# A gated cross-attention and expert block: projections as native fp32 products instead of three split ones

## The chip, the core and the metric

The kernel runs on one core of a Trainium2 chip. The metric is the device time of one execution in microseconds. A core has five engines that run side by side and meet at semaphores: TensorE (PE) multiplies matrices, VectorE (DVE) and ScalarE (ACT) work on tiles and read PE's results out of PSUM, GpSimd (POOL) works on tiles in SBUF, SyncE (SP) issues most transfers. Each engine works through its own program in order.

## The reference

For 128 sequences of 64 tokens with 128 features (8192 tokens) and a context of 96 features:

```python
def _L0_xattn_ref(x, context, g_x, b_x, g_c, b_c, Wq, Wk, Wv, Wo):   # H = 16 heads of DH = 64
    xn = layer_norm(x, g_x, b_x)
    cn = layer_norm(context, g_c, b_c)
    q = (xn @ Wq).reshape(B, N, H, DH).transpose(0, 2, 1, 3)
    k = (cn @ Wk).reshape(B, M, H, DH).transpose(0, 2, 1, 3)
    v = (cn @ Wv).reshape(B, M, H, DH).transpose(0, 2, 1, 3)
    sim = jnp.einsum('bhid,bhjd->bhij', q, k) * scale
    attn = jax.nn.softmax(sim, axis=-1)
    out = jnp.einsum('bhij,bhjd->bhid', attn, v)
    return out.transpose(0, 2, 1, 3).reshape(B, N, INNER) @ Wo
...
x = x + jnp.tanh(g_xattn[0]) * _L0_xattn_ref(_layernorm(x, axis=-1), ctx_768, ...)
x = x + jnp.tanh(g_ffn[0]) * _L0_ffn_ref(_layernorm(x, axis=-1), ...)
```

`_L0_ffn_ref` routes each token to the best of 14 experts by `x @ router_w`, applies that expert's two products (128 to 256 to 128, with an exact gelu between) and weighs the result with the router's probability. Everything is float32.

## The kernel before, in words

**Tiling.** Two sequences are a pair (128 tokens), two pairs a group (256 tokens, `GT`). There are 32 groups and 64 pairs. One step of the program handles one pair's attention; steps with even k and odd k alternate, and an even and an odd step make up one group. Four steps (k = 0 to 3) are one trip; trips 2 to 13 are a loop, the others are written out (`run`). Within a step each engine's function `step(p)` fixes the order of its work by hand; `Plan` gives group and pair numbers with a lag, so that in one step different stages work on different groups.

**Stages of a group.** Statistics and means of the inputs (DVE `stats_in`, `means_in`, three groups ahead), inverse roots by Newton steps on POOL (`roots`), normalisation on ACT (`norm_in`), transposes to feature-major on PE (`prep`, two groups ahead) with scale and shift on DVE (`prep`, `xf` and `cf`). Then twelve jobs on PE, one group ahead: jobs 0 to 3 are Q, 4 and 7 to 9 are K, 5, 6, 10, 11 are V. A job fills one of two PSUM banks of 512 columns (`psJ`), and ACT copies it out to `QT`, `KT` or `V` (line 570); a job waits for the copy of the one before the last. For a pair: `scores` (64 x 64 products into `psS`), row maximum and subtraction on DVE, exponential on ACT (`expo`), row sums and reciprocal on DVE, scaling by the reciprocals on POOL (`normalise`). One step later `probs_T` transposes the probabilities in two halves, copied out by ACT (`probs_out`), two steps later `value_sums` multiplies them with V into `psO`. One group later `out_proj` applies Wo, ACT scales (`attn_out`), PE transposes back (`post_a`), DVE adds the residual; then the second normalisation, its transposes (`post_b`), the router, the ranks within each expert, and scattering of the rows to DRAM by expert (`send`). After all groups comes the expert stage (`ffn`), one tile of 128 rows at a time, whose products are native fp32 (lines 973 and 983).

**The split products.** Every projection operand is kept as two fp32r tiles, a rounded high half and the rest as a low half; a product is three fp32r products (high with high, high with low, low with high) summed in PSUM:

```python
def split3(outs, w_h, w_l, r_h, r_l):
    pe.matmul(outs, w_h, r_h, start=True, stop=False)
    pe.matmul(outs, w_h, r_l, start=False, stop=False)
    return pe.matmul(outs, w_l, r_h, start=False, stop=True)
```

The halves are made in these places: of the weights at the start by ACT (`high`, line 554) and DVE (`low`, line 1162); of the inputs by POOL in each odd step (`split_in`, lines 463 to 467); of the attention values by ACT (`values_high`, line 603) and DVE (`values_low`, line 1074), both from `psO`. The scores, the value sums, the router and the experts are plain fp32 products. Transposes are products with an identity, one record each.

Of the kernel before, what the change touches and what calls it, by code (L numbers as in the profile page):

```python
# [33 lines left out]
P = 128  # L34
# [12 lines left out]
def gated_block_kernel(nc, x, ctx768, g_xattn, g_ffn, g_x, b_x, g_c, b_c, Wq, Wk, Wv, Wo,  # L47
# [25 lines left out]
    with ExitStack() as stack:  # L73
# [10 lines left out]
        Wq_h, Wq_l = sb("Wq_h", [P, INNER], F32R), sb("Wq_l", [P, INNER], F32R)  # L84
        Wk_h, Wk_l = sb("Wk_h", [C, INNER], F32R), sb("Wk_l", [C, INNER], F32R)
        Wv_h, Wv_l = sb("Wv_h", [C, INNER], F32R), sb("Wv_l", [C, INNER], F32R)
        Wo_h, Wo_l = sb("Wo_h", [P, M8, D], F32R), sb("Wo_l", [P, M8, D], F32R)
# [32 lines left out]
        OT_h, OT_l = sb("OT_h", [P, M8, GT], F32R), sb("OT_l", [P, M8, GT], F32R)  # L120
# [42 lines left out]
        HALF = M8 * GT  # L163
        raw_q, raw_k = QTf[:, HALF:HALF + INNER], QTf[0:C, HALF + INNER:HALF + 2 * INNER]
        raw_v, raw_o = Vf[0:C, HALF:HALF + INNER], Vf[:, HALF + INNER:HALF + 2 * INNER]
# [19 lines left out]
        s_raw = [sem(f"s_raw{i}") for i in range(4)]  # L185
# [3 lines left out]
        s_wh, s_wl = sem("s_wh"), sem("s_wl")  # L189
# [8 lines left out]
        s_hi, s_lo = sem("s_hi"), sem("s_lo")  # L198
# [5 lines left out]
        s_pv, s_oh, s_ol = sem("s_pv"), sem("s_oh"), sem("s_ol")  # L204
# [102 lines left out]
        def _(sp):  # L307
# [6 lines left out]
            for i, (w, raw) in enumerate(((Wq, raw_q), (Wk, raw_k), (Wv, raw_v))):  # L314
                sp.dma_start(raw, w).then_inc(s_raw[i], 16)
            sp.dma_start(raw_o.rearrange("p (m d) -> p m d", m=M8),
                         Wo.rearrange("(m p) d -> p m d", p=P)).then_inc(s_raw[3], 16)
# [59 lines left out]
        def _(pool):  # L377
# [75 lines left out]
            def split_in(p):  # L453

                g = p.group(-2)
                if g is None:
                    return
                par = p.par()

                pool.wait_ge(s_xf, 2 * (p.g + 3))  # L460
                if not (p.fixed and p.g < 0):
                    pool.wait_ge(s_job, 12 * (p.g + 1))
                pool.tensor_tensor(XT_h[:, par, :], xf[:, :], zero1[:, :].to_broadcast([P, GT]), ALU.add).then_inc(s_hi, 1)
                pool.tensor_tensor(CT_h[:, par, :], cf[:, :], zero1[0:C, :].to_broadcast([C, GT]), ALU.add).then_inc(s_hi, 1)
                pool.wait_ge(s_hi, 2 * (p.g + 3))
                pool.tensor_tensor(XT_l[:, par, :], xf[:, :], XT_h[:, par, :], ALU.subtract).then_inc(s_lo, 1)
                pool.tensor_tensor(CT_l[:, par, :], cf[:, :], CT_h[:, par, :], ALU.subtract).then_inc(s_lo, 1)

# [57 lines left out]
            split_in(Plan(-1, 2))  # L526
# [18 lines left out]
        def _(act):  # L545
# [7 lines left out]
            def weight_high(i, dst, raw):  # L553
                act.activation(dst, raw, ACT.Copy).then_inc(s_wh, 1)

# [40 lines left out]
            def values_high(p):  # L596

                s = p.pair(2)
                if s is None:
                    return  # L600
                act.wait_ge(s_pv, p.s - 1)
                dst = OT_h[:, :, (p.k % 2) * P:(p.k % 2 + 1) * P].rearrange("p m (b q) -> p b m q", b=2)
                act.activation(dst, psO[:, :].rearrange("p (b m q) -> p b m q", b=2, m=M8), ACT.Copy).then_inc(s_oh, 1)  # L603
# [27 lines left out]
            def route_exp(p):  # L631
                if p.group(3) is None:
# [4 lines left out]
            highs = ((Wq_h[:, :], raw_q), (Wk_h[:, :], raw_k), (Wv_h[:, :], raw_v),  # L637
                     (Wo_h[:, :, :].rearrange("p m d -> p (m d)"), raw_o))

            def high(i):  # L640
                act.wait_ge(s_raw[i], 16)
                weight_high(i, *highs[i])

            def step(p):
                if p.odd:
                    job(p, 8)
                    norm_x2(p)
                    job(p, 9)
                    values_high(p)
                    probs_out(p, 0)  # L650
                    norm_T(p)
                    job(p, 10)
                    job(p, 11)
                    expo(p)
                    probs_out(p, 1)
                    attn_out(p)
                else:
                    norm_in(p)
                    values_high(p)
                    job(p, 0)  # L660
                    job(p, 1)
                    expo(p)
                    job(p, 2)
                    job(p, 3)
                    probs_out(p, 0)
                    job(p, 4)
                    job(p, 5)
                    route_exp(p)
                    job(p, 6)
                    probs_out(p, 1)  # L670
                    job(p, 7)
                    if p.fixed and p.s == 0:
                        high(3)
# [16 lines left out]
            high(0)  # L690
            act.wait_ge(s_xf, 1)
            act.activation(XT_h[:, 0, :], xf[:, :], ACT.Copy).then_inc(s_hi, 1)
            act.wait_ge(s_xf, 2)
            act.activation(CT_h[:, 0, :], cf[:, :], ACT.Copy).then_inc(s_hi, 1)
            high(1)
            high(2)
# [34 lines left out]
        def _(pe):  # L731
# [6 lines left out]
            def split3(outs, w_h, w_l, r_h, r_l):  # L738

                pe.matmul(outs, w_h, r_h, start=True, stop=False)  # L740
                pe.matmul(outs, w_h, r_l, start=False, stop=False)  # L741
                return pe.matmul(outs, w_l, r_h, start=False, stop=True)  # L742

# [13 lines left out]
            def job(p, n):  # L757
# [5 lines left out]
                if n == 0:  # L763

                    pe.wait_ge(s_lo, 2 * (p.g + 2))
# [3 lines left out]
                if n < 5 or 7 <= n <= 9:  # L769
                    w_h, w_l, r_h, r_l = (Wq_h, Wq_l, XT_h, XT_l) if n < 4 else (Wk_h, Wk_l, CT_h, CT_l)  # L770
                    m0 = 2 * n if n < 4 else 0 if n == 4 else 2 * (n - 6)
                    for i in range(2):
                        cols = slice((m0 + i) * P, (m0 + i + 1) * P)
                        last = split3(bank[:, GT * i:GT * i + GT], w_h[:, cols], w_l[:, cols], r_h[:, par, :], r_l[:, par, :])
                else:
                    pr, h = (0, n - 5) if n < 7 else (1, n - 10)
                    tok, cols = slice(pr * P, pr * P + P), slice(512 * h, 512 * h + 512)
                    last = split3(bank[:, :], CT_h[:, par, tok], CT_l[:, par, tok], Wv_h[:, cols], Wv_l[:, cols])
# [25 lines left out]
            def value_sums(p):  # L804
# [6 lines left out]
                if not (p.fixed and p.s < 3):  # L811

                    pe.wait_ge(s_ol, p.s - 2)
# [25 lines left out]
            def out_proj(p):  # L839
# [3 lines left out]
                pe.wait_ge(s_oh, 2 * p.g)  # L843
# [160 lines left out]
        def _(dve):  # L1004
# [63 lines left out]
            def values_low(p):  # L1068

                if p.pair(2) is None:  # L1070
                    return
# [261 lines left out]
```

## Time and profile before

| | us |
|---|---|
| median of three runs (894.77 to 898.45) | 897.4 |
| the profiled execution | 898.14 |
| its span, first to last instruction | 896.4 |
| PE busy | 775.8 (87%) |
| DVE busy | 586.0 (65%) |
| ACT busy | 576.5 (64%) |
| POOL busy | 486.7 (54%) |

The span has three parts: a start of some 60 us with loads and the first groups, a steady part to about 670 us, and from about 720 us on the expert stage. The granted clock is a share of 2.4 GHz: 1.00 is that level, 0.50 is 1.2 GHz. Matmuls overlap in a pipeline, so what one costs is read from the distance of starts, not from its own length.

### The profile page before, as it was taken

What the parts mean: (1) busy time and instruction counts of PE and PEld (TensorE: products, weight loads), DVE (VectorE), ACT (ScalarE), POOL (GpSimd) and SP (SyncE); (2) the same over time, 40 slices, a digit from 0 to 9 for tenths busy, and PEclk for the clock granted to TensorE, in tenths of its full rate; (3) what the DMA queues carried; (4) which work ended last, traced back from release to release, by engine and by line L of the source; (5) the groups of instructions that cost most, each with busy time, mean ns of one, the idle gap of its engine ahead of it and who ended that gap; (6) DMA issues with size and microseconds to landing.
All of it is one profiled execution on the core that took longest, in us unless ns stands there. A gap on an engine that the chain in (4) does not pass through costs nothing. (4 is left out here: it accounts for less than half of the span.)

```text
span 896.4 us, 34983 instructions
## 1 busy us (share of the span) xinstructions
PE 775.8 (87%) x12705; PEld 708.5 (79%) x12706; DVE 586.0 (65%) x1580; ACT 576.5 (64%) x1180; POOL 486.7 (54%) x1071
## 2 busy tenths in 40 slices
PE   5779999999999999999999999999996557677673
PEld 5579988898888888888998888888885456566663
DVE  4256777777777777777777777777676344444442
ACT  4567777777777777777777777777773224443441
POOL 2544566655665656666556656566645424544453
PEclk8899999999999999999999999999998568887895
DMA  4920011111000000011110000000000043333310
GB/s 113 277 63 19 18 31 37 32 38 32 30 28 28 28 28 28 28 36 32 38 33 28 28 28 28 28 28 21 31 21 19 25 116 103 108 101 95 100 53 0
DMA packets 50525, 43.90 MB, mean 49 GB/s; under 512 B 14632, under 2 KB 46026, under 8 KB 50474
## 3 DMA queue, kind: packets, MB, share of 16 engines
q1 hardware_dynamic: 43898, 30.53, 12.3%
q0 software_dynamic: 5632, 12.67, 4.0%
q8 instruction: 33, 0.54, 0.3%
q10 hardware_dynamic: 944, 0.01, 0.1%
q14 instruction: 18, 0.15, 0.1%
HBM read 28.55 MB, written 15.68 MB: 49 GB/s over the span
## 5 line engine op out<-in xcount | busy, mean ns | idle before, releaser
L450 POOL TENSOR_TENSOR probs<-probs,row_inv 128x1024 f32<-128x1024 f32 x64 | 121.9, 1904 | 53.3 <-DVE row_inv L1066 52.4
L570 ACT ACTIVATE KT<-psJ 128x512 f32<-128x512 f32 x128 | 76.2, 595 | 56.0 <-PE psJ L742 53.5
L799 PE MATMUL psS<-KT,QT 64*64 64x64 f32 x4096 | 89.7, 223 | 18.4 <-issue 13.3
L1061 DVE TENSOR_REDUCE row_sum<-probs 128x16 f32<-128x1024 f32 x64 | 77.8, 1215 | 39.1 <-ACT probs L616 39.1
L799 PEld LDWEIGHTS psS<-KT,QT 64*64 64x64 f32 x4096 | 74.5, 135 | 34.4 <-issue 29.9
L610 ACT ACTIVATE PTs<-psT 128x512 f32<-128x512 f32 x128 | 75.8, 592 | 37.1 <-PE psT L836 37.1
L1074 DVE TENSOR_TENSOR OT_l<-psO,OT_h 128x1024 fp32r<-128x1024 f32 x64 | 78.2, 1221 | 24.7 <-ACT OT_h L603 24.7
L570 ACT ACTIVATE V<-psJ 128x512 f32<-128x512 f32 x128 | 73.2, 598 | 26.2 <-PE psJ L742 22.8
L1046 DVE TENSOR_REDUCE row_max<-psS 128x16 f32<-128x1024 f32 x64 | 76.2, 1191 | 17.6 <-PE psS L799 17.6
L836 PE MATMUL psT<-ident,probs 128*128 128x128 f32 x512 | 79.2, 277 | 3.2 <-POOL probs L450 2.3
L616 ACT ACTIVATE probs<-probs 128x1024 f32<-128x1024 f32 x64 | 67.7, 1058 | 21.3 <-DVE probs L1053 21.2
L603 ACT ACTIVATE OT_h<-psO 128x1024 fp32r<-128x1024 f32 x64 | 65.5, 1024 | 24.2 <-PE psO L821 24.2
L740 PE MATMUL psJ<-XT_h,Wq_h 128*128 128x256 f32 x256 | 78.0, 305 | 3.1 <-ACT QT L570 3.0
L740 PE MATMUL psJ<-CT_h,Wk_h 96*128 96x256 f32 x256 | 78.3, 306 | 2.3 <-ACT QT L570 2.3
L821 PE MATMUL psO<-PTs,V 64*64 64x64 f32 x4096 | 75.1, 222 | 4.3 <-issue 2.9
L1053 DVE TENSOR_TENSOR probs<-psS,row_max 128x1024 f32<-128x1024 f32 x64 | 78.1, 1220 | 1.1
L570 ACT ACTIVATE QT<-psJ 128x512 f32<-128x512 f32 x128 | 75.3, 593 | 4.7 <-PE psJ L742 1.0
L486 POOL DMA_INDIRECT rows_by_expert<-rows,place_i x64 | 64.4, 1007 | 25.6 <-issue 25.6
L821 PEld LDWEIGHTS psO<-PTs,V 64*64 64x64 f32 x4096 | 67.4, 136 | 8.9 <-issue 4.8
L741 PE MATMUL psJ<-CT_l,Wk_h 96*128 96x256 f32 x256 | 72.8, 284 | 0.0
L742 PE MATMUL psJ<-CT_h,Wk_l 96*128 96x256 f32 x256 | 72.4, 283 | 0.0
L742 PE MATMUL psJ<-XT_h,Wq_l 128*128 128x256 f32 x256 | 72.0, 281 | 0.0
(202 smaller groups left out, 2227.5 us busy)
## 6 DMA issues: line engine op xcount, KB each, us to landing
V<-rows_by_expert SPq DMA_DIRECT2D x40, 129.0 KB
QT<-rows_by_expert SPq DMA_DIRECT2D x40, 129.0 KB
x_in<-in_x_dram SPq DMA_DIRECT2D x32, 128.0 KB, 2.2
x_res<-in_x_dram SPq DMA_DIRECT2D x32, 128.0 KB, 2.1
c_in<-in_ctx_dram SPq DMA_DIRECT2D x32, 96.0 KB, 2.3
rows_by_expert<-pad_row SPq DMA_DIRECT2D x1, 1806.0 KB, 12.0
w_sb<-in_L_ffn_w_dram SPq DMA_DIRECT2D x1, 1792.0 KB, 8.3
rows_by_expert<-rows,place_i POOLq DMA_INDIRECT x64
```

The lines of the kernel that those rows point to most:

```text
L450: pool.tensor_tensor(pr, pr, row_inv[:, p.k % 2, :].unsqueeze(2).to_broadcast([P, 16, SEQ]), ALU.mult).then_inc(s_norm, 1)
L570: act.activation(dst, psJ[n % 2][:, :], ACT.Copy).then_inc(s_jobev, 1)
L610: act.activation(PTs[:, (p.k - 1) % 2, half, :], psT[:, :], ACT.Copy).then_inc(s_ptev, 1)
L740: pe.matmul(outs, w_h, r_h, start=True, stop=False)
L742: return pe.matmul(outs, w_l, r_h, start=False, stop=True)
L799: last = pe.matmul(psS[64 * c:64 * c + 64, col:col + SEQ], QT[part, p.par(), 2 * g + c, tok], KT[part, p.par(), 2 * g + c, tok], start=Tru ...
L821: last = pe.matmul(psO[64 * h:64 * h + 64, 512 * b + SEQ * m:512 * b + SEQ * m + SEQ], V[part, p.par(1), p.k % 2, head * DH:head * DH + DH ...
L836: last = pe.transpose(psT[:, P * g:P * g + P], src, ident[:, :])
L1046: dve.tensor_reduce(row_max[:, :], psS[:, :].rearrange("p (n k) -> p n k", k=SEQ), AX.X, ALU.max).then_inc(s_max, 1)
L1053: dve.tensor_tensor(probs[:, p.k % 2, :, :], psS[:, :].rearrange("p (n k) -> p n k", k=SEQ), row_max[:, :].unsqueeze(2).to_broadcast([P, 1 ...
L1061: dve.tensor_reduce(row_sum[:, :], pr, AX.X, ALU.add).then_inc(s_sum, 1)
L1074: dve.tensor_tensor(OT_l[:, :, cols].rearrange("p m (b q) -> p b m q", b=2), psO[:, :].rearrange("p (b m q) -> p b m q", b=2, m=M8), OT_h[ ...
```

## The change

Every projection (Q, K, V, output) becomes one product of two plain fp32 operands. The high and low tiles and all operations that make them go; the weights are loaded straight into their tiles, each with its own semaphore, and DVE's `prep` writes the double-buffered `XT` and `CT` itself. ACT copies the attention values once (`values`). The order inside a step is new on PE, ACT and DVE; at the start `means_in` comes ahead of `prep` on DVE.

```diff
-        Wq_h, Wq_l = sb("Wq_h", [P, INNER], F32R), sb("Wq_l", [P, INNER], F32R)
...
+        Wq_sb, Wk_sb, Wv_sb = sb("Wq_sb", [P, INNER]), sb("Wk_sb", [C, INNER]), sb("Wv_sb", [C, INNER])
+        Wo_sb = sb("Wo_sb", [P, M8, D])
...
-        xf, cf = sb("xf", [P, GT]), sb("cf", [C, GT])
-        XT_h, XT_l = sb("XT_h", [P, 2, GT], F32R), sb("XT_l", [P, 2, GT], F32R)
-        CT_h, CT_l = sb("CT_h", [C, 2, GT], F32R), sb("CT_l", [C, 2, GT], F32R)
+        XT, CT = sb("XT", [P, 2, GT]), sb("CT", [C, 2, GT])
...
POOL, odd step
-                    split_in(p)
                     send(p)
                     normalise(p)
...
ACT, odd step
                     job(p, 8)
                     norm_x2(p)
+                    values(p)
+                    norm_T(p)
                     job(p, 9)
-                    values_high(p)
+                    job(p, 10)
                     probs_out(p, 0)
-                    norm_T(p)
-                    job(p, 10)
-                    job(p, 11)
                     expo(p)
-                    probs_out(p, 1)
+                    job(p, 11)
                     attn_out(p)
+                    probs_out(p, 1)
ACT, even step
-                    norm_in(p)
-                    values_high(p)
                     job(p, 0)
+                    norm_in(p)
                     job(p, 1)
-                    expo(p)
                     job(p, 2)
-                    job(p, 3)
                     probs_out(p, 0)
+                    job(p, 3)
                     job(p, 4)
+                    probs_out(p, 1)
                     job(p, 5)
-                    route_exp(p)
                     job(p, 6)
-                    probs_out(p, 1)
+                    expo(p)
+                    values(p)
                     job(p, 7)
-                    if p.fixed and p.s == 0:
-                        high(3)
+                    route_exp(p)
...
PE, job
-                        last = split3(bank[:, GT * i:GT * i + GT], w_h[:, cols], w_l[:, cols], r_h[:, par, :], r_l[:, par, :])
+                        last = pe.matmul(bank[:, GT * i:GT * i + GT], w[:, (m0 + i) * P:(m0 + i + 1) * P], src[:, par, :],
+                                         start=True, stop=True)
...
-                    last = split3(bank[:, :], CT_h[:, par, tok], CT_l[:, par, tok], Wv_h[:, cols], Wv_l[:, cols])
+                    last = pe.matmul(bank[:, :], CT[:, par, pr * P:pr * P + P], Wv_sb[:, 512 * h:512 * h + 512],
+                                     start=True, stop=True)
PE, out_proj
-                pe.wait_ge(s_oh, 2 * p.g)
+                pe.wait_ge(s_ot, 2 * p.g)
                 for m in range(M8):
-                    pe.matmul(psM[:, 0:GT], Wo_h[:, m, :], OT_h[:, m, :], start=(m == 0), stop=False)
-                    pe.matmul(psM[:, 0:GT], Wo_l[:, m, :], OT_h[:, m, :], start=False, stop=False)
-                pe.wait_ge(s_ol, 2 * p.g)
-                for m in range(M8):
-                    last = pe.matmul(psM[:, 0:GT], Wo_h[:, m, :], OT_l[:, m, :], start=False, stop=(m == M8 - 1))
+                    last = pe.matmul(psM[:, 0:GT], Wo_sb[:, m, :], OT[:, m, :], start=(m == 0), stop=(m == M8 - 1))
PE, odd step
-                        pe.wait_ge(s_wl, 4)
+                        pe.wait_ge(s_wo, 16)
+                    job(p, 8)
+                    prep(p)
                     scores(p)
-                    prep(p)
-                    job(p, 8)
+                    value_sums(p)
                     job(p, 9)
-                    value_sums(p)
+                    post_b(p)
+                    job(p, 10)
                     probs_T(p, 0)
-                    job(p, 10)
-                    post_b(p)
+                    out_proj(p)
                     job(p, 11)
-                    out_proj(p)
                     probs_T(p, 1)
PE, even step (after: job 0, scores, value_sums, post_a, jobs 1 and 2, probs_T 0, router,
jobs 3 and 4, probs_T 1, jobs 5 and 6, rank, job 7)
-                    scores(p)
...
+                        job(p, 0)
+                        scores(p)
                     value_sums(p)
-                    job(p, 0)
+                    post_a(p)
                     job(p, 1)
...
DVE, odd step
+                    prep(p)
+                    weight(p)
                     scores_max(p)
-                    weight(p)
-                    prep(p)
-                    values_low(p)
                     scores_sub(p)
                     sums(p)
DVE, even step
                     stats_in(p)
+                    scores_max(p)
+                    residual(p)
                     means_in(p)
-                    scores_max(p)
-                    scores_sub(p)
-                    residual(p)
                     means_x2(p)
                     route(p)
+                    scores_sub(p)
                     places(p)
-                    values_low(p)
                     sums(p)
```

## Rows read from the trace of the kernel before

**Rows 1.** The page: busy us (share of the span) x instructions.

```profile
PE 775.8 (87%) x12705; PEld 708.5 (79%) x12706; DVE 586.0 (65%) x1580; ACT 576.5 (64%) x1180; POOL 486.7 (54%) x1071
```

**Rows 2.** Stretches: length, busy PE, PEld, DVE, ACT, POOL, then PEclk, DMA share, GB/s.

```profile
40.00:60.00 20.00, 16.18 (x257) 14.30 (x257) 8.70 (x18) 11.11 (x19) 7.09 (x11) 0.80 0.51 146
...
140.00:340.00 200.00, 195.10 (x3585) 178.51 (x3583) 152.36 (x369) 152.21 (x282) 120.04 (x278) 1.00 0.10 29
...
690.00:720.00 30.00, 13.25 (x129) 10.98 (x128) 12.97 (x66) 7.43 (x17) 13.36 (x48) 0.61 0.05 18
```

**Rows 3.** PE's waits, 100 to 650 us: total us, times, longest us.

```profile
PE psS L799 <- issue: 13.3, 28, 0.5
```

**Rows 4.** PE's waits, 18 to 100 us.

```profile
PE psJ L740 <- ACT QT L570: 5.3, 4, 3.0
PE psS L799 <- DVE Wo_l L1162: 3.0, 1, 3.0
```

**Rows 5.** PE's timeline near 305 us: start, length, line, product (out<-in), form, count.

```profile
302.44 0.28 PE L742 MATMUL psJ<-XT_h,Wq_l 128*128 128x256 f32 x1
...
303.50 0.28 PE L742 MATMUL psJ<-XT_h,Wq_l 128*128 128x256 f32 x1
...
305.69 0.51 PE L881 MATMUL psM<-rw_sb,n2T 128*128 128x14 f32 x4
306.05 0.37 PE L740 MATMUL psJ<-CT_h,Wk_h 96*128 96x256 f32 x1
...
307.07 0.40 PE L741 MATMUL psJ<-Wv_l,CT_h 96*128 96x512 f32 x1
307.31 0.39 PE L742 MATMUL psJ<-Wv_h,CT_l 96*128 96x512 f32 x1
...
309.47 0.28 PE L742 MATMUL psJ<-CT_h,Wk_l 96*128 96x256 f32 x1
309.68 1.16 PE L799 MATMUL psS<-KT,QT 64*64 64x64 f32 x64
```

**Rows 6.** The page's groups: busy us, mean ns of one, idle before, releaser.

```profile
L450 POOL TENSOR_TENSOR probs<-probs,row_inv 128x1024 f32<-128x1024 f32 x64 | 121.9, 1904 | 53.3 <-DVE row_inv L1066 52.4
L570 ACT ACTIVATE KT<-psJ 128x512 f32<-128x512 f32 x128 | 76.2, 595 | 56.0 <-PE psJ L742 53.5
...
L1061 DVE TENSOR_REDUCE row_sum<-probs 128x16 f32<-128x1024 f32 x64 | 77.8, 1215 | 39.1 <-ACT probs L616 39.1
...
L1074 DVE TENSOR_TENSOR OT_l<-psO,OT_h 128x1024 fp32r<-128x1024 f32 x64 | 78.2, 1221 | 24.7 <-ACT OT_h L603 24.7
...
L616 ACT ACTIVATE probs<-probs 128x1024 f32<-128x1024 f32 x64 | 67.7, 1058 | 21.3 <-DVE probs L1053 21.2
```

**Rows 7.** PE's timeline in the expert stage: native products at 2.4, then 1.2 GHz.

```profile
775.90 0.61 PE L973 MATMUL psT<-KT 128*128 128x128 f32 x4
...
776.80 0.27 PE L965 MATMUL psJ<-ident,QT 128*128 128x128 f32 x1
...
786.81 1.06 PE L973 MATMUL psT<-KT 128*128 128x128 f32 x4
787.67 1.01 PE L983 MATMUL psO<-w_sb,KT 128*128 x4
```

**Rows 8.** PE's timeline in the drain, output projection at 1.2 GHz.

```profile
683.16 0.41 PE L846 MATMUL psM<-OT_h,Wo_l 128*128 128x256 f32 x1
683.37 0.41 PE L845 MATMUL psM<-OT_h,Wo_h 128*128 128x256 f32 x1
```

**Rows 9.** Timeline of the start: filler products, ACT's normalisation, PE's wait [idle before <-releaser].

```profile
15.01 3.39 PE L939 MATMUL psO<-ident 128*128 128x128 f32 x20
...
34.20 0.88 ACT L580 ACTIVATE zx<-x_in,shift,rstd 128x128 f32<-128x128 f32 x2 [2.01 <-POOL shift L443]
...
36.32 0.39 PE L740 MATMUL psJ<-XT_h,Wq_h 128*128 128x256 f32 x1 [3.03 <-ACT QT L570]
```

**Rows 10.** PE's timeline one group after the scores at 309.68.

```profile
330.27 1.16 PE L799 MATMUL psS<-KT,QT 64*64 64x64 f32 x64
```

More of the change, by code:

```diff
@@ L184, in gated_block_kernel @@
         s_small, s_ffn, s_bias = sem("s_small"), sem("s_ffn"), sem("s_bias")
-        s_raw = [sem(f"s_raw{i}") for i in range(4)]
+        s_wq, s_wk, s_wv, s_wo = sem("s_wq"), sem("s_wk"), sem("s_wv"), sem("s_wo")
         s_in = [sem("s_in0"), sem("s_in1")]
@@ L313, in _ @@
             load_in(1, 1, 0)
[L314 to L317, printed above, removed]
+            sp.dma_start(Wq_sb[:, :], Wq).then_inc(s_wq, 16)
+            sp.dma_start(Wk_sb[:, :], Wk).then_inc(s_wk, 16)
+            sp.dma_start(Wv_sb[:, :], Wv).then_inc(s_wv, 16)
+            sp.dma_start(Wo_sb[:, :, :], Wo.rearrange("(m p) d -> p m d", p=P)).then_inc(s_wo, 16)
             for g in (2, 3):
@@ L451, in normalise @@
                                    ALU.mult).then_inc(s_norm, 1)
[L453 to L467, printed above, removed]
             def send(p):
@@ L736, in misc_free @@
                     pe.wait_ge(*misc[0])
[L738 to L742, printed above, removed]
             def prep(p):
@@ L904, in step @@
                     if p.fixed and p.s == 1:
-                        pe.wait_ge(s_wl, 4)
+                        pe.wait_ge(s_wo, 16)
+                    job(p, 8)
+                    prep(p)
                     scores(p)
-                    prep(p)
-                    job(p, 8)
+                    value_sums(p)
                     job(p, 9)
-                    value_sums(p)
+                    post_b(p)
+                    job(p, 10)
                     probs_T(p, 0)
-                    job(p, 10)
-                    post_b(p)
+                    out_proj(p)
                     job(p, 11)
-                    out_proj(p)
                     probs_T(p, 1)
                 else:
-                    scores(p)
                     if p.fixed and p.s == 0:
+                        scores(p)
                         job(Plan(-1, 2), 10)
                         job(Plan(-1, 2), 11)
+                        job(p, 0)
+                    else:
+                        job(p, 0)
+                        scores(p)
                     value_sums(p)
-                    job(p, 0)
+                    post_a(p)
                     job(p, 1)
-                    post_a(p)
+                    job(p, 2)
                     probs_T(p, 0)
-                    job(p, 2)
+                    router(p)
                     job(p, 3)
-                    router(p)
                     job(p, 4)
+                    probs_T(p, 1)
                     job(p, 5)
-                    probs_T(p, 1)
+                    job(p, 6)
                     rank(p)
-                    job(p, 6)
                     job(p, 7)
@@ L945, in _ @@
             for n in range(10):
-                if n in (0, 4, 5):
-                    pe.wait_ge(s_wl, (0, 4, 5).index(n) + 1)
+                if n == 0:
+                    pe.wait_ge(s_wq, 16)
+                if n == 4:
+                    pe.wait_ge(s_wk, 16)
+                if n == 5:
+                    pe.wait_ge(s_wv, 16)
                 if n == 7:
@@ L1034, in prep @@
                 dve.wait_ge(s_prep, p.g + 3)
-                if not (p.fixed and p.g < -1):
-                    dve.wait_ge(s_lo, 2 * (p.g + 2))
-                dve.tensor_scalar(xf[:, :], psM[:, 0:GT], gx_col[:, :], bx_col[:, :], ALU.mult, ALU.add).then_inc(s_xf, 1)
-                dve.tensor_scalar(cf[:, :], psM[0:C, GT:2 * GT], gc_col[:, :], bc_col[:, :], ALU.mult,
+                if not (p.fixed and p.g < 0):
+                    dve.wait_ge(s_job, 12 * (p.g + 1))
+                dve.tensor_scalar(XT[:, p.par(), :], psM[:, 0:GT], gx_col[:, :], bx_col[:, :], ALU.mult, ALU.add).then_inc(s_xf, 1)
+                dve.tensor_scalar(CT[:, p.par(), :], psM[0:C, GT:2 * GT], gc_col[:, :], bc_col[:, :], ALU.mult,
                                   ALU.add).then_inc(s_xf, 1)
```

88 lines of the change are left out of this document (19 added, 69 removed).

## The prediction

> **What bounds the kernel now.** I read the page's busy line first: TensorE (PE) is busy 87% of the span, VectorE 65%, ScalarE 64%, GpSimd 54% [rows 1]. An average over unlike stages says little, so the second view is the table of stretches [rows 2]. Between 140 and 340 us, in the steady part, PE is busy 195.1 of 200 us at a granted clock of 1.00 (the 2.4 GHz level). From 40 to 60 us the table shows 0.80, in the drain (690 to 720 us) 0.61. The third view is what PE waited for. From 100 to 650 us there is one line: 28 pauses of at most 0.5 us before the scores, put down to "issue" [rows 3]. PE waits there for no other engine, so the middle of the kernel is bound by PE, and what other engines do less of is worth nothing there. The waits of the first 100 us are of another kind [rows 4]: 5.3 us in four waits for evacuations of Q by ScalarE, and 3.0 us for the low half of Wo.
>
> **The price of one product block.** I count all projections in blocks of 256 streamed columns. One split block is three fp32r records. They start 118 ns apart: (303.50 - 302.44) / 9 [rows 5]; a record of 512 columns lasts 235 ns (307.07 to 307.31). A block costs 3 x 0.118 = 0.353 us. A job is two blocks; 128 evacuations of jobs of K [rows 6] make 256 blocks, Q and V have as many, and the output projection has eight in each of 32 groups, 256 more: 1024 blocks, or 362 us of PE's time.
>
> No native block of 256 columns is in the trace. The nearest rows are the FFN's products, native fp32 with 128 columns. One native product leaves two records, and eight of them take 776.80 - 775.90 = 0.90 us, 112.5 ns each [rows 7]. Do these 112 ns go into streaming the columns or into loading weights? The router's native records have 14 columns and the same 128 x 128 weights, and four of them take 0.36 us, 90 ns each [rows 5]: a weight load needs no more than 90, so the 112 is streaming. At the 1.2 GHz level it is plainer. There a native record of 128 columns takes (787.67 - 786.81) / 4 = 215 ns [rows 7], and an fp32r record of 256 columns 0.21 us [rows 8]. A native record therefore spends two streamings of its columns, and the two records of one product spend four, where the split spends three.
>
> A native block of 256 then costs 2 x 2 x 112.5 = 450 ns if all of it scales, and 438 ns if the 6 ns above 256 columns / 2.4 GHz are paid once a record. I take 445. The ends: 427 ns (1024 columns at 2.4 GHz and nothing else) and 471 ns (four passes at the 118 ns of fp32r). The far lower end, if a record streamed once however wide it is, is 2 x 118 = 236 ns; that is a rival below.
>
> The Trainium skill ("FP8 and Floating Point Precision", section TensorE Precision Notes) says that true FP32 takes "4 passes through PE array". Read with the price of an fp32r pass it would give 471 ns and 27 us more than my sum; the FFN's rows, native themselves, put a pass at 112.5 ns and I keep to them.
>
> **The sum, part by part.**
> - Products: 1024 x (0.445 - 0.353) = +94 us. PE has nothing to hide it in, since its only idle time in the steady part is the pauses of [rows 3] (ends: 1024 x 0.074 = +76, 1024 x 0.118 = +121).
> - Removed from the others: the low half of the attention values on VectorE, 64 x 1.22 us [rows 6], the four splitting operations on GpSimd in each odd step, the halves of the weights. PE waited for none of these after 100 us [rows 3]: worth 0 in the steady part. Against a gain: PE cannot start earlier than it does. Against a loss: these are pure removals. VectorE's preparation now waits for the last job of the group two before, which ended in the step before, and the four weight loads only change their tiles: 0.
> - Start: the filler products end at 15.01 + 3.39 = 18.4 us [rows 9] and stay, so the first projection starts no earlier. After that the kernel before stumbles. ScalarE's normalisation in step 0 waits for GpSimd's inverse roots until 34.20 us, so PE waits 3.0 us for the Q evacuation queued behind it [rows 9], and before the scores of step 1 it waits 3.0 us for Wo's low half [rows 4]. In between the granted clock falls to the 1.2 GHz level: 0.80 over 40 to 60 us [rows 2], so about 8 us at half rate, worth some 4 us. In the changed kernel statistics and means of the third group come before the preparation, no splitting stands ahead of the roots on GpSimd, the Wo half is gone and the evacuation of job 0 stands ahead of the normalisation. Most of 5.3 + 3.0 + 4 = 12 us goes; late next is ScalarE, whose four normalisations stand between evacuations, about 1 us. I take -11 (ends: -15, 0).
> - Order on PE: entering a run of 64 x 64 records costs extra: 0.21 us from the last fp32r record to the first score instead of 0.12 [rows 5]. A group enters such runs three times before, twice after (scores, then value sums in both steps): -0.09 x 32 = -3 (ends: -6, 0).
> - Moved waits: the exponential now stands behind the evacuation of job 6, the values behind it, the subtraction of the maximum behind the routing chain; job 7's evacuation and the routing exponential are queued behind exponential and values on ScalarE, and row sums behind the places on VectorE. I laid an even and an odd step of about 11.5 us out with the durations of [rows 6] and the new price of a job. Exponential at 10.9 (behind job 6), row sum at 12, reciprocal, then GpSimd's normalisation at 13.5 to 15.4; the first transposes that need it stand at 16.9, 1.5 us later. Values of the even step are out at 12.9, the next value sums want psO at 13.6: 0.7 us to spare. Normalised rows are ready 0.5 us ahead of their transposes. So 0, with 0.5 us the thinnest cover; that thin cover gives the second rival.
> - Drain: two output projections run at the 1.2 GHz level, where a pass costs 0.21 us [rows 8]: 2 x 8 x 0.21 = +3.4 instead of the 1.5 counted above, so +2. With no jobs between them the later subtraction lengthens two steps, and the missing 1.22 us on VectorE shortens them: 0 (ends: -3, +5).
> - FFN after 720 us: none of its lines change, 0.
>
> Together +94 - 11 - 3 + 2 = +82 us. The profiled execution took 898.1 us (span 896.4 and 1.7 around it), the median of the runs is 897.4, 0.7 below: 898.1 + 82 - 0.7 is 979.
>
> **The rivals.**
> *One streaming per record.* If a native record streams its columns once whatever their number, a block costs 236 ns, and PE loses 1024 x 0.117 = 120 us. ScalarE, busy 152 of 200 us in the steady part [rows 2], would then stand a little short of the bound, so not all is realised: the 20.6 us of a group (309.68 to 330.27, [rows 5, 10]) would fall to about 17.5, 32 x 3 = 96 and the start's 11 less: 790 us. It decides by one number, the distance of two records of a 256-column native product: below some 180 ns (half of 353 and the 12 that start and order give, spread over 1024 blocks) the kernel is faster. For it speaks only that no native row has 256 columns. Against it stand the 215 ns of [rows 7] and the 0.21 of [rows 8]. The Trainium skill ("Perfetto Trace Analysis", section Engine Utilization) gives the array's output rate as "÷2 for FP32_LOW_HIGH"; taken as the price of the whole product that is this rival, taken per record it is my forecast, and the rows bear out the second. 5%.
>
> *A wait in the new order takes over.* If the chain from scores to normalised probabilities, or the evacuation of values before the next value sums, comes later than laid out, PE stops in every group; 0.5 to 1.5 us a group is 16 to 48 us, so 995 to 1027, 1010 in the middle. For it: the exponential is moved behind the last-but-one job of its step, and margins are 0.5 to 1.5 us. Against it: steps are 1.4 us longer, ScalarE and VectorE have a fifth of each step free [rows 2], and VectorE loses 1.22 us a step. 12%.
>
> *PE's extra time is partly free.* If PE's busy time hides stalls that its modelled ends paper over, the group grows by less than 2.9 us; with half of it hidden, 979 - 47 = 932. For it: a busy share of modelled ends is not PE at its peak. Against it: the 118 ns repeat without a gap record after record [rows 5]. 5%. That all of it is hidden I give 1%.
>
> **How the numbers follow.** The forecast has the remaining 77%, its own range 957 to 1006 from the ends of the block price (-18, +27) and of start and order. The range I give, 952 to 1008, holds nearly all of it and half of the second rival, and leaves out the fast rival and the hidden one. A difference under 0.5%, 4.5 us, is what a measurement of this kernel can't tell from none: that needs a block price within 4 ns of 365 ns, 1%. Faster has the first rival, 5%, slower 94%.
>
> **What would show it.** Records of a projection 220 to 225 ns apart in the steady part, two a block; the group period up from 20.6 to about 23.4 us; PE still waiting for "issue" alone between 100 and 650 us; VectorE's busy share in the steady part falling from 76% [rows 2] to about 57% ((15.7 - 2.4) / 23.4); the waits for Wo's low half and the 3.0 us for Q gone, and the clock 1.00 from 30 us on. A distance near 118 ns would make the forecast wrong in sign; a wait of PE for GpSimd's probabilities or ScalarE's values in each group would show the second rival.

## The result, and the profile after

The changed kernel takes 922.68 us (median of ten runs, 919.94 to 925.32), the kernel before 897.15 in the same session (892.02 to 901.26): 1.0289 times the time [1.0263, 1.0314]. The forecast was 979 us, the range 952 to 1008. The sign was right, the size was not: +25 us instead of +82.

The page of the changed kernel: the span, the busy line that answers to [rows 1], and its product and score groups.

```profile
span 920.8 us, 32913 instructions
PE 825.9 (90%) x11809; PEld 675.8 (73%) x11810; DVE 512.4 (56%) x1510; ACT 571.1 (62%) x1174; POOL 408.6 (44%) x947
...
L720 PE MATMUL psJ<-CT,Wk_sb 96*128 96x256 f32 x512 | 132.2, 391 | 0.0
...
L792 PE MATMUL psM<-OT,Wo_sb 128*128 128x256 f32 x512 | 119.2, 387 | 0.5 <-ACT n2T L598 0.5
...
L746 PE MATMUL psS<-KT,QT 64*64 64x64 f32 x4096 | 75.2, 223 | 1.6 <-DVE probs L1002 0.9
```

The steady stretch that answers to the second row of [rows 2], then PE's waits for 100 to 650 us, where [rows 3] had 28 pauses.

```profile
140.00:340.00 200.00, 200.00 (x3220) 161.15 (x3221) 124.69 (x333) 145.91 (x271) 89.74 (x225) 1.00 0.09 28
```

```profile
PE psO L768 <- issue: 0.3, 1, 0.3
```

PE is busy without a hole, at a granted clock of 1.00. Its timeline over one group (start, length, line, product, form, count), with the even step's scores at 305.73, and GpSimd's scatters of that group:

```profile
300.01 3.62 PE L792 MATMUL psM<-OT,Wo_sb 128*128 128x256 f32 x16
303.47 1.02 PE L724 MATMUL psJ<-Wv_sb,CT 96*128 96x512 f32 x2
...
305.73 1.16 PE L746 MATMUL psS<-KT,QT 64*64 64x64 f32 x64
306.71 1.12 PE L768 MATMUL psO<-PTs,V 64*64 64x64 f32 x64
...
321.53 3.62 PE L792 MATMUL psM<-OT,Wo_sb 128*128 128x256 f32 x16
324.98 1.02 PE L724 MATMUL psJ<-Wv_sb,CT 96*128 96x512 f32 x2
```

```profile
299.60 1.03 POOL L461 DMA_INDIRECT rows_by_expert<-rows,place_i  x1 [0.51 <-issue]
300.94 0.97 POOL L461 DMA_INDIRECT rows_by_expert<-rows,place_i  x1 [0.30 <-issue]
```

Sixteen native records of 256 columns take 324.98 - 321.53 = 3.45 us, 215.6 ns each, so a block costs 0.431 us. From one output projection to the next this group takes 21.5 us (321.53 - 300.01); by the starts of scores over 20 groups from 154 us on the mean is 21.57, where the kernel before has 20.54. And the even scores take 306.71 - 305.73 = 0.98 us. Now the same two views of the kernel before, at its even scores:

```profile
319.47 1.10 PE L799 MATMUL psS<-KT,QT 64*64 64x64 f32 x41
321.06 0.65 PE L799 MATMUL psS<-KT,QT 64*64 64x64 f32 x23 [0.49 <-issue]
321.58 1.16 PE L821 MATMUL psO<-PTs,V 64*64 64x64 f32 x64
```

```profile
318.26 1.05 POOL L486 DMA_INDIRECT rows_by_expert<-rows,place_i  x1 [0.48 <-issue]
319.61 0.97 POOL L486 DMA_INDIRECT rows_by_expert<-rows,place_i  x1 [0.30 <-issue]
```

These are the pauses of [rows 3]. The scores take 2.1 us here (321.58 - 319.47), 1.1 more than in the changed kernel, so the pause is longer than its "0.49": the 41st record's modelled end hides part of it. PE stops while GpSimd's second scatter runs and goes on 0.48 us after its end (319.61 + 0.97 = 320.58). In the changed kernel the scatters fall beside the output projection and what stands just before it, and the pause is gone.

By the row maximum of the fourth pair, that of the last pair and the first product of the expert stage, the spans' difference of 24.4 us divides so: -6.8 at the start, +33.4 over the 30 groups between, -2.8 in the drain, +0.7 in the expert stage.

### The profile page after: what moved, and what is told of

Its sections match the earlier page's. It is cut to its first block and busy times, and to the rows that moved or that the text cites. A ratio compares the mean times of both kernels' runs of the same rounds, so it can differ in the third digit from the quotient of the medians.

```text
span 920.8 us, 32913 instructions
## 1 busy us (share of the span) xinstructions
PE 825.9 (90%) x11809; PEld 675.8 (73%) x11810; DVE 512.4 (56%) x1510; ACT 571.1 (62%) x1174; POOL 408.6 (44%) x947
## 5 line engine op out<-in xcount | busy, mean ns | idle before, releaser
L720 PE MATMUL psJ<-CT,Wk_sb 96*128 96x256 f32 x512 | 132.2, 391 | 0.0
L720 PE MATMUL psJ<-XT,Wq_sb 128*128 128x256 f32 x512 | 128.6, 385 | 0.8 <-ACT QT L540 0.8
L724 PE MATMUL psJ<-Wv_sb,CT 96*128 96x512 f32 x256 | 126.0, 594 | 0.8 <-ACT KT L540 0.8
L792 PE MATMUL psM<-OT,Wo_sb 128*128 128x256 f32 x512 | 119.2, 387 | 0.5 <-ACT n2T L598 0.5
L792 PEld LDWEIGHTS psM<-OT,Wo_sb 128*128 128x128 f32 x512 | 97.1, 195 | 13.5 <-ACT n2T L598 0.9
L720 PEld LDWEIGHTS psJ<-CT,Wk_sb 96*128 96x128 f32 x512 | 91.7, 189 | 14.8 <-ACT V L540 2.0
L720 PEld LDWEIGHTS psJ<-XT,Wq_sb 128*128 128x128 f32 x512 | 89.8, 190 | 10.9 <-ACT QT L540 1.7
L783 PEld LDWEIGHTS psT<-ident,probs 128*128 128x128 f32 x512 | 63.9, 141 | 39.6 <-issue 31.8
L746 PE MATMUL psS<-KT,QT 64*64 64x64 f32 x4096 | 75.2, 223 | 1.6 <-DVE probs L1002 0.9
L932 PE MATMUL psO<-w_sb,KT 128*128 x320 | 60.7, 321 | 17.5 <-ACT KT L671 15.4
```

The lines of the kernel that those rows point to most:

```text
L720: last = pe.matmul(bank[:, GT * i:GT * i + GT], w[:, (m0 + i) * P:(m0 + i + 1) * P], src[:, par, :], start=True, stop=True)
L724: last = pe.matmul(bank[:, :], CT[:, par, pr * P:pr * P + P], Wv_sb[:, 512 * h:512 * h + 512], start=True, stop=True)
L746: last = pe.matmul(psS[64 * c:64 * c + 64, col:col + SEQ], QT[part, p.par(), 2 * g + c, tok], KT[part, p.par(), 2 * g + c, tok], start=Tru ...
L783: last = pe.transpose(psT[:, P * g:P * g + P], src, ident[:, :])
L792: last = pe.matmul(psM[:, 0:GT], Wo_sb[:, m, :], OT[:, m, :], start=(m == 0), stop=(m == M8 - 1))
L932: last = pe.matmul(psO[:, o:o + D], hid_T[i % 4][:, P * k:P * k + P], w2_sb[:, bass.ds(at[k], D)], start=(k == 0), stop=(k == FK - 1))
```

## Experiments

The question was where some 50 us of the growth expected over those 30 groups went (30 x 32 blocks at 0.092, less 3, are 85; measured were 33). Three things could have removed the pauses: that the scatters no longer stand beside the even scores (S), PE's new order (O), or native products, with fewer instructions (N). Ratios are to the kernel before, run in the same session.

**Scatters first, nothing else.** The kernel before; the scatters wait for no splitting.

```diff
             def step(p):
                 if p.odd:
-                    split_in(p)
                     send(p)
+                    split_in(p)
                     normalise(p)
```

> The kernel before with one swap: in GpSimd's odd step the scatter of the routed rows (send) comes ahead of the four splitting operations. Theory S (scatter): while GpSimd's second indirect transfer of a group is under way, and about 1.4 us after it was issued, PE gets no new instructions for about 1 us; this shows only when it falls into the runs of 64 x 64 records, as it did in the kernel before in each group's even scores. The swap moves it 2.7 us earlier, into 256- and 512-column records: the pause goes, 28 x 1.0 us less, about 869 us. Theory O (order on PE): the pause belongs to transposes, scores and value sums standing next to each other: it stays, 897 us. Theory N (instruction count of the split products): stays, 897 us.

Measured: 867.31 us, 0.9723 [0.9674, 0.9772]. S. Its timeline around the even scores:

```profile
310.97 1.16 PE L799 MATMUL psS<-KT,QT 64*64 64x64 f32 x64
```

```profile
306.14 1.05 POOL L486 DMA_INDIRECT rows_by_expert<-rows,place_i  x1 [0.48 <-issue]
307.49 0.97 POOL L486 DMA_INDIRECT rows_by_expert<-rows,place_i  x1 [0.30 <-issue]
```

The scatters end 2.5 us ahead of the scores, which run through; PE is busy 546.3 of the 550 us from 100 to 650 us, where it was 535.4. Groups of 19.4 and 19.8 us alternate (scores at 291.56, 310.97 and 330.77), and in every other one the router takes 0.3 us longer; the mean over 22 groups is 19.62. The 30 groups between the fourth pair's row maximum and the last take 25.6 us less (610.7 to 585.1), and the medians of the session differ by 24.8. So the pauses cost some 26 us, not the 13.3 of [rows 3]. (The spans differ by 29.9, but 4 us of that lie in the expert stage, which the edit doesn't touch.)

**Split products in the new order.** PE's, ScalarE's and VectorE's steps are those of the changed kernel; products and splitting are those of the kernel before (diff of PE's odd step; the other steps alike).

```diff
-                    scores(p)
-                    prep(p)
                     job(p, 8)
-                    job(p, 9)
+                    prep(p)
+                    scores(p)
                     value_sums(p)
-                    probs_T(p, 0)
-                    job(p, 10)
+                    job(p, 9)
                     post_b(p)
-                    job(p, 11)
+                    job(p, 10)
+                    probs_T(p, 0)
                     out_proj(p)
+                    job(p, 11)
                     probs_T(p, 1)
```

> The split products of the kernel before in the new order on PE, ScalarE and VectorE (high halves of the values after job 3 in even steps, low halves after the subtraction; start and GpSimd as before). Theory S: GpSimd's second scatter now falls beside job 0, whose records are 118 ns, ahead of the scores; most of the pause is hidden: 19.5 us a group, about 868 us. Theory O: the pause goes with the old order: 868 us. Theory N: the pause stays: 897 us.

Measured: 884.71 us, 0.9911 [0.9885, 0.9936]: between the two. The pause is gone, so native products are not what removes it (N falls), but other waits have come. PE's waits, 100 to 650 us:

```profile
PE psM L849 <- DVE OT_l L1077: 8.6, 24, 0.4
PE psJ L740 <- ACT KT L570: 6.5, 27, 0.2
PE psO L821 <- issue: 1.8, 3, 0.8
```

Here the scatters keep their place behind the splitting, and it is PE's even scores that have moved. They begin 0.63 us after the second scatter's end (313.16 + 0.97 = 314.13):

```profile
313.16 0.97 POOL L486 DMA_INDIRECT rows_by_expert<-rows,place_i  x1 [0.30 <-issue]
314.76 1.16 PE L799 MATMUL psS<-KT,QT 64*64 64x64 f32 x64
```

So S covers this run too, and either half of the change, the new order or the missing splitting, was enough to take the scatters off the scores.

**Native products in the old order.** The changed kernel with the step orders of the kernel before on PE, ScalarE and VectorE (the start of PE's odd step stands for them).

```diff
-                    job(p, 8)
-                    prep(p)
                     scores(p)
-                    value_sums(p)
+                    prep(p)
+                    job(p, 8)
                     job(p, 9)
+                    value_sums(p)
...
```

> The native products of the changed kernel with the order inside the step of the kernel before on PE, ScalarE and VectorE (start, loads and GpSimd as in the changed kernel, so no splitting ahead of the scatter). The group is 20.45 us before; native blocks add 32 x (0.431 - 0.353) less 0.5 of entry costs, 2.0 us. Theory S: no splitting ahead of the scatter, so the pause has moved out of the scores: 20.45 + 2.0 - 1.0 = 21.45 us a group, about 923 us as the changed kernel. Theory O: old order, pause stays: 22.5 us a group, about 955 us. Theory N: fewer instructions, pause gone, 923 us.

Measured: 992.69 us, 1.1144 [1.1093, 1.1195]; every theory missed. The even scores run through (one row of 64 records, at 307.93), so the new order is not needed for that either. But PE now waits, 100 to 650 us, for another thing, and the timeline of ScalarE, GpSimd and PE shows what precedes it:

```profile
PE psM L792 <- ACT n2T L598: 35.2, 23, 1.9
```

```profile
298.29 1.60 PE L768 MATMUL psO<-PTs,V 64*64 64x64 f32 x64
298.98 1.05 POOL L461 DMA_INDIRECT rows_by_expert<-rows,place_i  x1 [0.48 <-issue]
...
300.33 0.97 POOL L461 DMA_INDIRECT rows_by_expert<-rows,place_i  x1 [0.30 <-issue]
301.92 1.02 ACT L572 ACTIVATE OT<-psO 128x1024 f32<-128x1024 f32 x1 [2.55 <-remote]
303.32 0.39 ACT L598 ACTIVATE n2T<-psM 128x256 f32<-128x256 f32 x1
...
303.84 0.91 PE L792 MATMUL psM<-OT,Wo_sb 128*128 128x256 f32 x3 [1.18 <-ACT n2T L598]
```

Without splitting ahead of them the scatters have moved beside the value sums, which in every other group stretch from 1.05 to 1.5 us. ScalarE's copy of OT, whose sums are done at about 299.9, starts 0.62 us after the second scatter's end (0.55 to 0.64 in every group from 200 to 350 us), and what is queued behind it comes late.

**The same, scatters behind the normalising.**

```diff
                 if p.odd:
-                    send(p)
                     normalise(p)
+                    send(p)
```

> e2_native_old (native products in the old order, 992.7 us, groups of 23.6 to 24.0 us) with one edit: GpSimd's scatters of a group come behind its normalising in the odd step, so that they no longer fall beside the value sums and the copy of OT. Theory C (the 70 us by which e2 was slower than the changed kernel are the scatters holding ScalarE's copy of OT, and with it the output projection): the wait of PE for n2T goes, groups of 21.3 to 21.8 us, 915 to 930 us. Theory D (the old order by itself is slow with native products, because norm_T and n2T stand behind job 9): the wait stays, groups of 23 us or more, 970 to 995 us.

Measured: 963.95 us, 1.0794 [1.0756, 1.0833]: between C and D. The trace is of the shortest of its five runs, 952.91 us. The wait for n2T is gone, and ScalarE's copy of OT starts on time. Groups still take 22.7 us in the mean. PE's waits, 100 to 650 us:

```profile
PE psM L824 <- DVE rows L1026: 13.8, 24, 0.9
```

The later scatters free their row buffer later; VectorE, which fills it, waits 2.8 us a group, and PE's router for VectorE, 0.6 us. So part of what made the old order slow was the scatters' place; whether all of it was, this run doesn't say.

**The changed kernel, scatters held back.** GpSimd also waits for the row sums of its own step.

```diff
                 pool.wait_ge(s_id, p.g - 2)
+                pool.wait_ge(s_inv, p.s + 1 if not p.fixed else min(p.s + 1, PAIRS))
```

> The changed kernel with one wait more: GpSimd holds its two scatters until the row sums of its own odd step are ready, some 4.5 us later, so that the second one falls beside the scores and value sums of the next even step. Theory S: a pause of about 1 us comes back before scores or value sums in each group, about 28 us: 950 us. Theories O and N: order and instruction count on PE are unchanged, no pause: 923 us.

Measured: 930.9 us, 1.0443 [1.0401, 1.0485]. A part of S: the second scatter ran from 309.47 to 310.44, the scores began only at 310.03, and they took 1.20 us instead of 0.98. The 30 groups take 8.8 us more than in the changed kernel (652.9 against 644.1). I had placed the scatter too early for the full effect.

**The scatters twice.** Scatters first, as in the first experiment, and the same rows once more at the old place.

```diff
                     send(p)
                     split_in(p)
+                    send_again(p)
                     normalise(p)
```

> e3_send_first, with the same two row tiles scattered a second time, to the same rows, at the place where the kernel before has its scatters (behind the splitting). Theory S (GpSimd's scatters hold PE while they fall beside the even scores, 28 times about 1 us): the pause in the even scores is back, 895 to 900 us. Theory N (the pause came from something else in the order behind the splitting): no pause, 867 to 872 us.

Measured: 982.11 us, 1.1021 [1.098, 1.1063]: S, and stronger than expected. PE and GpSimd at the even scores:

```profile
324.52 1.40 PE L813 MATMUL psS<-KT,QT 64*64 64x64 f32 x51
326.40 0.28 PE L813 MATMUL psS<-KT,QT 64*64 64x64 f32 x2 [0.48 <-issue]
327.13 0.34 PE L813 MATMUL psS<-KT,QT 64*64 64x64 f32 x3 [0.45 <-issue]
327.85 0.40 PE L813 MATMUL psS<-KT,QT 64*64 64x64 f32 x8 [0.38 <-issue]
```

```profile
325.08 0.99 POOL L499 DMA_INDIRECT rows_by_expert<-rows,place_i  x1
326.37 0.97 POOL L499 DMA_INDIRECT rows_by_expert<-rows,place_i  x1 [0.30 <-issue]
```

Both scatters now lie over the scores: 51 records, then two or three every 0.7 us, and the rest 0.5 us after the second scatter's end. The scores take 3.6 us. Afterwards the granted clock falls; stretches of this kernel (length, busy PE, PEld, DVE, ACT, POOL, then PEclk):

```profile
325.00:327.00 2.00, 1.08 (x37) 0.70 (x28) 1.18 (x9) 2.00 (x6) 1.62 (x2) 1.00 0.18 66
327.00:329.00 2.00, 1.49 (x68) 1.37 (x72) 0.71 (x1) 0.06 (x1) 1.98 (x2) 0.99 0.42 131
329.00:331.00 2.00, 2.00 (x27) 1.88 (x19) 1.74 (x2) 1.02 (x1) 0.27 (x1) 0.50 0.21 50
331.00:333.00 2.00, 2.00 (x14) 2.00 (x13) 0.24 (x1) 1.26 (x3) 0.00 (x0) 0.65 0.00 0
```

The 30 groups take 103 us more than in the first experiment (687.8 against 585.1). An estimate accounts for them: 27 pauses of 2.6 us are 70, and a mean clock of 0.94 over the 550 us from 100 to 650 us, where the first experiment had 1.00, gives some 33.

The trace also tells the scatter from its transfers. No DMA packet at all moves from 323.2 to 326.6 us, and the 96 packets of these two scatters come between 326.6 and 328.5. But PE is held before that: after its record at 325.33 the next ones start at 325.67 and 326.40, while the first scatter runs.

**The second pair of scatters with 32 bytes a row.** Instead of 1032, into a tensor of their own.

```diff
-                    pool.indirect_dma_start(rows_dram, ...
-                                            rows[:, par, t, :], None)
+                    pool.indirect_dma_start(small_dram, ...
+                                            rows[:, par, t, 0:8], None)
```

> e5_scatter_twice (982 us, PE pauses of 30.3 us in 70 runs of scores), with the second pair of scatters cut from 1032 bytes a row to 32, into a DRAM tensor of their own. Theory I (the scatter's instruction holds PE, whatever it moves): the pauses stay, 970 to 990 us. Theory T (the transfers hold PE): the pauses go or shrink to a tenth, 866 to 885 us.

Measured: 984.69 us, 1.0973 [1.092, 1.1026]: I. The scatters still last 0.96 and 0.99 us, and PE's waits, 100 to 650 us, are:

```profile
PE psS L814 <- issue: 33.0, 75, 0.5
```

So it isn't the bytes: with a thirty-second of them the pauses stay. The number of rows, and so of transfers, was the same here; that the hold begins before any transfer moves is shown by the experiment above. The Trainium skill ("Perfetto Trace Analysis", section DMA Instruction - SWDGE (GPSIMD)) says that the profiler's slice of such a DMA ends when its descriptors are written, not when the data has moved; the unchanged 0.96 and 0.99 us agree.

**The output projection alone native.** With scatters first. The low halves are still made, and left out of this product.

```diff
-                for m in range(M8):
-                    pe.matmul(psM[:, 0:GT], Wo_h[:, m, :], OT_h[:, m, :], ...
-                    pe.matmul(psM[:, 0:GT], Wo_l[:, m, :], OT_h[:, m, :], ...
                 pe.wait_ge(s_ol, 2 * p.g)
                 for m in range(M8):
-                    last = pe.matmul(psM[:, 0:GT], Wo_h[:, m, :], OT_l[:, m, :], ...
+                    last = pe.matmul(psM[:, 0:GT], Wo_h[:, m, :].bitcast(F32), OT_h[:, m, :].bitcast(F32), ...
```

> e3_send_first with the output projection alone as a single native product per block, of the high halves only: the low halves are still made and waited for, and are left out of the product. 256 blocks go from three split records to one native product. Theory P (a block costs 0.431 us instead of 0.353, and nothing else moves): +20 us, 887 us. Theory E (each run of split records also pays on entry, so that a run that goes native gives some of it back): 879 to 884 us. Theory F (PE has slack here that swallows it): 867 to 870 us.

Measured: 898.14 us, 1.0073 [1.0041, 1.0104], 31 us above the first experiment by the medians. More than any theory, because the edit put the wait for the low half ahead of the whole product:

```profile
PE psM L846 <- DVE OT_l L1072: 7.9, 27, 0.3
```

**The same without that wait.**

```diff
-                pe.wait_ge(s_ol, 2 * p.g)
                 for m in range(M8):
```

> e9_out_native (898.1 us; 27 waits of 0.3 us for OT_l) without PE's wait for the low halves of OT, which its single native product doesn't read. The low halves are left out of the output projection, as in e9. Theory P (e9's 31 us over e3_send_first were 20 us of product, 256 blocks at 0.078, and the wait): 886 to 890 us. Theory E (besides, a run of split records pays on entry): 880 to 885 us. Theory W (the wait only moves to another row): 895 to 900 us.

Measured: 889.54 us, 0.9912 [0.9889, 0.9936]. P: (0.9912 - 0.9723) x 897 is 17 us, with an uncertainty of 5. The product itself says it more sharply. Its first record and the one behind it, in this kernel and in the first experiment:

```profile
311.28 3.72 PE L845 MATMUL psM<-OT_h,Wo_h 128*128 128x256 f32 x16
314.83 0.60 PE L836 MATMUL psT<-ident,probs 128*128 128x128 f32 x4
```

```profile
327.30 0.38 PE L845 MATMUL psM<-OT_h,Wo_h 128*128 128x256 f32 x1
...
330.24 0.60 PE L836 MATMUL psT<-ident,probs 128*128 128x128 f32 x4
```

That is 3.55 us against 2.94: +0.61, where eight blocks at 0.078 are 0.62. The mean group grows by less, from 19.62 to 20.07 us, since the longer router of the first experiment is gone.

**The start alone.** Scatters first, split products, and three moves of the changed kernel's start: the means, GpSimd's roots ahead of the splitting, and Wo's halves (which the changed kernel drops) made earlier. ScalarE's order within a step stays that of the kernel before.

```diff
-            prep(Plan(-1, 2))
             means_in(Plan(-1, 2))
+            prep(Plan(-1, 2))
```

> The kernel before with two edits: GpSimd's two scatters of a group ahead of its splitting (as in e3_send_first, 867.3 us), and the start of the changed order with split products kept: the next group's means ahead of preparing the table on VectorE, the roots ahead of the splitting on GpSimd, the halves of Wo made after job 1 and after the scores' subtraction. Theory A (the start is a term of its own, worth some 11 us, and has nothing to do with the products): 856 us, first row_max of pair 3 about 11 us earlier, the loop's groups as in e3_send_first. Theory B (the start's gain is one of native products, with no halves to make): 867 us.

Measured: 862.63 us, 0.9682 [0.9639, 0.9726], the fastest of all. Against scatters first it is -4 us by the ratios, uncertain by 6; by the spans -5.1 (866.5 to 861.4), 3.7 of it by the fourth pair. Between A and B: the first row maximum comes at 29.94 us instead of 35.21, that of the fourth pair at 64.20 instead of 67.93. PE's waits from 18 to 100 us show where the rest went:

```profile
PE psJ L740 <- ACT QT L570: 7.4, 4, 5.0
```

The 3.0 us for Wo's low half of [rows 4] are gone, and the longest wait for Q has grown from 3.0 to 5.0. Here Q's evacuation stands on ScalarE behind an exponential that waits for VectorE:

```profile
55.89 1.06 ACT L616 ACTIVATE probs<-probs 128x1024 f32<-128x1024 f32 x1 [4.97 <-DVE probs L1053]
57.48 0.58 PE L740 MATMUL psJ<-CT_h,Wk_h 96*128 96x256 f32 x1 [4.95 <-ACT QT L570]
```

In the changed kernel the exponential stands behind the evacuation of job 6, and PE's longest wait from 18 to 100 us is 0.8.

## Why the prediction was wrong

- **The steady part, taken as a constant plus the products: the step that failed.** I took the 28 pauses of [rows 3] over into the forecast. I asked of the removed splitting only whether PE waited for it, and answered "worth 0 in the steady part". But splitting stood ahead of the scatters in GpSimd's queue and so placed them beside the even scores, and I did not ask either where the new order puts those scores; "issue" named no engine, and I took that for no cause. A pause also cost 1.1 us, not the 0.5 of the wait view. Shown: the scatters moved alone give -25 us (-25.6 over the 30 groups), and a second pair at the old place +115.
- **Block price, 0.445.** Measured 0.431, near the low end of 0.427: 14 of the error's 56 us. The nearest row's 6 ns above its streaming time did not come back. The output projection made native alone confirms 0.078 a block. The direction, four streamings against three, held, but its proof did not. The 90 ns that I took as room for a weight load is a mean over unlike distances. From its second record on the router's records of 14 columns start (305.94 - 305.72) / 2 = 0.11 us apart (rows behind this list), as far as native ones of 128 columns; at the 1.2 GHz level, from 713.31 us on, they are 0.21 us apart, again like those. So the 112 ns need not be streaming, [rows 7, 8] did not exclude the first rival, and its 5% rested on a wrong reading. As far as the rows go, it was luck that it fell; what rejects it is the 215.6 ns of the changed kernel. In the prediction the Trainium skill ("FP8 and Floating Point Precision", section TensorE Precision Notes) stood for four passes; the runs agree with the four, at 107.8 ns a pass and not fp32r's 118.
- **Order on PE, -3.** What is left of a mean group after pause and products is 21.57 - 19.62 - 32 x 0.078 = -0.5 us, some -16 in all. It is a remainder, so the sum below closes by its making. Distances of starts put 0.15 of it in scores and value sums, where I had 0.09, and 0.15 in the longer router of the kernel with scatters first; the rest lies among products and transposes, and its cause is open.
- **Start, -11.** The fourth pair is 6.8 us earlier although its groups carry longer products (about 5 us), so -12: right in the changed kernel. Whether it stands without the new order is not shown: with split products and ScalarE's old order three of its moves were worth 4 to 5 us, as one wait took the place of another.
- **Drain, +2.** Measured -2.8. I had priced both native output projections at the lower level. The first ran at a granted clock of 0.91 (705.34 to 709.19, 3.85 us), where the split one had 0.57 (681.93 to 686.72, 4.79 us); the second ran at 0.56, near the level that I had assumed. What else shortened the drain is open.
- **Moved waits 0, expert stage 0:** right. PE waits for no other engine in the steady part, and VectorE's busy share is 62%. I had said 57%, of a longer group.

The router's records in the kernel before, from the second one on and then the last alone:

```profile
305.72 0.48 PE L881 MATMUL psM<-rw_sb,n2T 128*128 128x14 f32 x3
...
305.94 0.26 PE L881 MATMUL psM<-rw_sb,n2T 128*128 128x14 f32 x1
```

The sum by rows: 1024 x 0.078 = +80, pauses -26, order -16, start -12 and drain -3 come to +23, where the spans differ by 24.4. The rival that came nearest is the third, PE's extra time partly free (932 us, 5%). I put it down to modelled ends and held the even spacing of the fp32r records against it. The spacing was even where I looked; the hidden stall was in the scores.

## What to carry to other kernels

A pause put down to "issue" can have a cause on another engine, as here: look up what every other engine starts in the microsecond before, and measure the pause from start to start. When an operation is removed from a queue, ask where the next one in that queue lands and what it lies beside. Here one line moved on GpSimd, with split products kept, made the kernel 2.8% faster, and with the earlier start 3.2%, while the change itself cost 2.9%.

## What the runs showed of the hardware

- GpSimd's indirect scatters (0.96 to 1.05 us each) hold up PE's runs of 64 x 64 records: 41 to 51 records still run, then a few at a time, until about 0.5 us after the scatter's end. Rows of 32 bytes hold it as long as rows of 1032, and the hold begins before the first packet moves. Beside projections, whose records start 118 to 235 ns apart, the same scatters cost nothing that shows. Why is open. That PE runs out of instructions there, with short records alone, would fit, but no run shows it; and from 150 to 609 us, with a pause in every group, the kernel before has no packet on an instruction queue. Nor does a run settle whether ScalarE's late copy of OT in the native kernel of the old order has the same cause, since in another run a scatter lay beside that copy without delay.
- The pauses can cost more than themselves: after the pause of 2.6 us the granted clock fell to 0.50, the 1.2 GHz level. With the pauses of 1.1 us in the kernel before it stayed at 1.00 from 100 to 650 us.
- One native fp32 product of 256 columns is two records of 215.6 ns; three fp32r records come to 353. Native records of 14 and of 128 columns both start 112 ns apart, so from 128 columns the price of 256 can't be read.
